# Graph network on one core: the bias of the last messages of two hops moved from DVE to POOL

**Profiler page.** How to read it: one execution, slowest core, us unless ns; L and a number is a source line. 1 busy time by engine, 2 the same in 40 slices (tenths; PEclk the granted TensorE clock), 3 DMA queues, 4 the chain that set the end, 5 groups by cost and what they waited for, 6 DMA issues and landing times. The chain is left out here.

```text
span 1885.8 us, 40567 instructions
## 1 busy us (share of the span) xinstructions
PE 1408.1 (75%) x10014; PEld 1282.0 (68%) x10014; DVE 1581.5 (84%) x6059; ACT 1343.1 (71%) x6481; POOL 1134.1 (60%) x1204
## 2 busy tenths in 40 slices
PE   1366888888887737688788878774158898888887
PEld 1256788888887637587777777764146787777776
DVE  5665999999996526589999999898259999999998
ACT  0489899999995336699999989986245565555551
POOL 3577777777740067777777766000477777777750
PEclk8578999999998957799999999998579999999999
DMA  2122333333331221134555545336324556655654
GB/s 57 41 60 75 90 105 107 105 107 107 104 87 51 73 66 54 53 95 113 145 150 143 141 135 146 91 105 181 94 75 131 155 158 161 162 157 154 164 145 130
DMA packets 302424, 211.00 MB, mean 112 GB/s; under 512 B 29448, under 2 KB 283207, under 8 KB 302167
## 3 DMA queue, kind: packets, MB, share of 16 engines
q1 hardware_dynamic: 264248, 130.25, 24.8%
q0 software_dynamic: 37920, 77.74, 15.3%
HBM read 130.62 MB, written 77.25 MB: 110 GB/s over the span
## 5 line engine op out<-in xcount | busy, mean ns | idle before, releaser
L2026 POOL DMA_INDIRECT ec_raw<-x,src_col x391 | 369.9, 946 | 280.9 <-issue 278.8
L1430 POOL DMA_INDIRECT eb_raw<-sums,src_col x391 | 376.5, 963 | 250.4 <-issue 233.7
L1430 POOL DMA_INDIRECT early_raw<-in_x,src_col x383 | 363.7, 950 | 127.3 <-issue 120.3
L2065 PE MATMUL ec_sum_ps<-ec_ring,ec_select 128*128 x1568 | 219.9, 290 | 47.1 <-DVE ec_stage L2215 37.1
L2065 PEld LDWEIGHTS ec_sum_ps<-ec_ring,ec_select 128*128 128x128 f32 x1568 | 196.7, 196 | 83.8 <-issue 77.2
L1482 PE MATMUL eb_sum_ps<-eb_ring,eb_select 128*128 x1568 | 219.4, 291 | 43.6 <-issue 31.3
L1482 PEld LDWEIGHTS eb_sum_ps<-eb_ring,eb_select 128*128 128x128 f32 x1568 | 199.5, 202 | 58.5 <-issue 55.2
L1482 PE MATMUL ea_sum_ps<-ea_ring,ea_select 128*128 x1568 | 208.0, 285 | 15.9 <-DVE ea_select L1832 6.1
L1482 PEld LDWEIGHTS ea_sum_ps<-ea_ring,ea_select 128*128 128x128 f32 x1568 | 194.6, 199 | 21.8 <-issue 20.2
L2099 ACT ACTIVATE ec_turned<-ec_turn_ps 128x512 f32<-128x512 f32 x98 | 58.5, 597 | 193.1 <-PE ec_turn_ps L2042 193.1
L1457 PE MATMUL ea_prod_ps<-w_t,ea_turned 128*128 128x129 f32 x784 | 122.6, 304 | 94.4 <-ACT ea_turned L1528 83.3
(11 more groups left out here) (322 smaller groups left out, 3992.8 us busy)
## 6 DMA issues: line engine op xcount, KB each, us to landing
sums<-ea_stage SPq DMA_DIRECT2D x98, 256.0 KB
x<-eb_stage SPq DMA_DIRECT2D x98, 256.0 KB
ec_stage<-x SPq DMA_DIRECT2D x196, 128.0 KB
eb_x_in<-in_x SPq DMA_DIRECT2D x97, 256.0 KB
out<-ec_stage SPq DMA_DIRECT2D x97, 256.0 KB
early_raw<-in_x,src_col POOLq DMA_INDIRECT x391, 2.4
eb_raw<-sums,src_col POOLq DMA_INDIRECT x391
ec_raw<-x,src_col POOLq DMA_INDIRECT x391
```

What stands on the lines that cost most here:

```text
L1430: nc.gpsimd.indirect_dma_start(out=raw[:, at * D:(at + 1) * D], out_offset=None, in_=source, in_offset=bass.IndirectOffsetOnAxis(ap=c.src_ ...
L2026: nc.gpsimd.indirect_dma_start(out=raw[:, at * D:(at + 1) * D], out_offset=None, in_=x2, in_offset=bass.IndirectOffsetOnAxis(ap=c.src_col[ ...
L2065: return pe.matmul(sum_ps[n % 2][:, r * D:(r + 1) * D], select[n % 2][:, 2 * r + j, :], ring[:, bass.ds(where, D)], **flags)
```

**Timings so far.**

| what | value |
|---|---|
| median of 3 runs | 1894.55 us (1888.82 to 1894.82) |
| the profiled execution | 1887.48 us, span 1885.8 us |
| busy share of the span | PE 75%, DVE 84%, ACT 71%, POOL 60% |
| 460 to 520 us (hop 1, gathers running), busy | PE 51.28, DVE 58.13, ACT 58.34, POOL 45.38 us |
| 580 to 640 us (hop 1, last quads), busy | PE 47.96, DVE 41.61, ACT 24.81, POOL 0 us |
| 1200 to 1300 us (hop 2, last quads), busy | PE 75.04, DVE 89.44, ACT 91.52, POOL 0 us |

**Reference program.**

```python
def hgcn_conv(x, src, dst, w, W, b):
    h = hyp_linear(x, W, b)                # product W x and bias, joined by mobius_add
    xt = logmap0(h)
    agg = segment_sum(w[:, None] * xt[src], dst, N)
    return hyp_act(proj(expmap0(agg)))
def mobius_add(x, y):
    x2, y2, xy = sum(x * x), sum(y * y), sum(x * y)
    num = (1 + 2 * xy + y2) * x + (1 - x2) * y
    den = 1 + 2 * xy + x2 * y2
    return num / clip(den, 1e-15)
...
h = relu(layernorm(x)); h = proj(expmap0(h))
h = hgcn_conv(h, src, dst, edge_weight, W1, b1)      # hop 1
x = x + hgcn_conv(h, src, dst, edge_weight, W2, b2)  # hop 2
```

**Change tried.** From quad 84 on (`POOLED`, the last two groups) DVE does not add the bias. POOL, after its last gather, makes for each quad the product of bias and factors in one of two buffers, one quad ahead within a group, and adds it to the four scaled tiles in one operation. TensorE waits for two semaphores in place of one.

```diff
+    POOLED = plan.begin[-2]
...
+    part = [sb(f"bias_part{i}", [P, 4 * D]) for i in range(2)]
...
+        def bias_part(p):
+            par, k = place(p)
+            pool.wait_ge(late_factors, plan.group[p] - plan.group[LATE] + 1)
+            at_least(pool, pooled_messages, p - POOLED - 1)
+            nc.gpsimd.tensor_tensor(tiles(part[p % 2][:, :]), under(c.bias[layer][:, :], 4), over(bias_facs[par][:, k:k + 4], D),
+                                    ALU.mult).then_inc(parted, 1)
+
+        for p in range(POOLED, NQ):
+            if p in plan.begin:
+                bias_part(p)
+            if p + 1 < NQ and p + 1 not in plan.begin:
+                bias_part(p + 1)
+            pool.wait_ge(late_scaled, p - LATE + 1)
+            pool.wait_ge(parted, p - POOLED + 1)
+            nc.gpsimd.tensor_tensor(ring_quad(p), ring_quad(p), part[p % 2][:, :], ALU.add).then_inc(pooled_messages, 1)
...
-            pe.wait_ge(messages, 4 * min(n + AHEAD + 1, NQ))
+            pe.wait_ge(messages, 4 * min(n + AHEAD + 1, POOLED))
+            at_least(pe, pooled_messages, min(n + AHEAD + 1, NQ) - POOLED)
...
+            by_dve = [p for p in back if p < POOLED]
...
             for r in range(4):
-                for p in back:
+                for p in by_dve:
                     add_bias(p, r)
                     meanwhile()
```

More of the change, by code:

```diff
@@ L1383, in fused_hop @@
     messages = sem("messages")
+    parted, pooled_messages = sem("parted"), sem("pooled_messages")
     selected = sem("selected")
```

**Forecast.** POOL was to bound the gathers; after them a ring of waits, then TensorE, bounds hop 1, and ACT is mostly busy in hop 2. Sum: 1894.55 - 5 (hop 1) - 4 (hop 2), about 1885 us; range 1876 to 1894.

**Outcome.** The kernel needs nearly the same time, 0.29% more.

The changed kernel takes 1895.28 us (median of 20 runs, 1891.74 to 1900.88) against 1889.78 us for the kernel before (20 runs): the ratio is 1.0029, with a 95% interval of 1.002 to 1.0038. It is slower by 5.5 us. The median of before that the forecast started from, 1894.55 us, came from three runs and was some 5 us high.

What follows compares the result with a forecast made beforehand.

Steps and rivals of the forecast that it cites:

- the two drains: Hops 1 and 2 after the last gather: the 14 quads of each where alone the change was said to act.
- The change takes the four bias additions, about 1.4 us a quad, or 19 us a hop, from DVE.: After the last gather, DVE loses four additions of 344 ns a quad, and its selection no longer stands behind them.
- With the product beside the ring except at the start of a group: After the last gather, POOL's product of bias and factors was put outside the ring, except when a group starts.
- the ring: Hop 1's pace-setting waits: TensorE multiplies, ACT scales, DVE adds bias and selects, TensorE takes the quad after next.
- One POOL addition in the ring, estimated at 0.6 to 1.1 us.: One 512-column POOL addition replaces DVE's four, estimated from a 524 ns fill; ring to shrink some 2 us per two quads.
- the forecast's slower case: A two-input POOL pass over 2 us makes POOL the ring: 28 quads, 0.5 us more each, about 1908 us; chance 0.10.
- "Some 5 us to gain" in hop 1: After hop 1's last gather TensorE bounds: 49 of 56 us working, about 11 idle before sums, perhaps 5 of that staying.
- 4 us to win in hop 2: ACT busy 91.5 of 100 us; winnable: about its 8.2 us of waits, part of TensorE's 11.2 for selections; taken as 4.
- run bunched, which costs a little of it: Last group's small chain steps, with fewer DVE operations to lie between, bunch and cost a little of hop 1's gain.
- While gathers run, POOL's own rate sets the pace.: Before the last gather ends, POOL bounds the kernel and the change adds nothing there.
- 3.1 us of TensorE work: One part of TensorE's 49 us of work in 56 us of hop 1 (30.8 + 15.1 + 3.1).
- 5 us of loads and branches: Part of TensorE's about 11 us idle before hop 1's sums: perhaps 5 us loading slot numbers and branches, which stays.

**Why the prediction was wrong.**

The forecast was a gain of 9 us; the kernel became 5.5 us slower. The main cause of the loss is that POOL's passes hold up DVE. In the changed kernel POOL makes 28 passes per hop, of 1.05 to 1.38 us on the mean of each kind, and DVE operations that begin during a pass and read two tensors of SBUF mostly wait until it ends. Over the two drains operations took 5.5 us (hop 1) and 16.1 us (hop 2) longer than usual, and nothing in the kernel before. With the bias left out on both engines the kernel was 0.13% faster than before; the changed kernel is 0.29% slower; so POOL's work costs 0.42%, about 8 us. The same passes beside the unchanged kernel, with nobody waiting for them, made it 0.66% slower, 12.5 us. With the products left out and only the additions kept, the loss was gone.

In hop 1 one step of the way to the end is seen: two steps of the last group's chain were held to 1.15 and 0.93 us, and ACT waited 2.37 us for the logarithm's input, with the next quad's scaling behind it. That wait was 0.67 us with no POOL work and 1.63 us with the additions alone; the drain of hop 1 took 109.4, 110.1 and 110.8 us in these three kernels. In hop 2 TensorE waits for DVE's selections, which stand in DVE's queue behind what is held up: the profile puts this wait at 7.5 us with no POOL work, 8.3 with the additions alone and 11.2 in the changed kernel, and the drain took 111.6, 113.9 and 117.7 us. What part of the loss each held operation caused was not shown.

The Trainium skill, in "SBUF — State Buffer", section "Who interferes with whom", says that DVE and GpSimd share one pair of SBUF ports as an exclusive lock. A DVE instruction with two SBUF inputs contends with a GpSimd instruction that reads SBUF and not with one that only writes; a tensor_scalar in a two-port mode contends with either. The traces agree: a POOL addition stretched the node finish (two SBUF inputs) from 0.34 to 1.36 us, a fill left it at 0.34 us and stretched a TENSOR_SCALAR to 1.05 us. (That this one ran in a two-port mode no trace shows.) The selection, one of whose inputs lies in PSUM, keeps its 1.48 us under POOL's passes.

The forecast's steps in turn:

- *"The change takes the four bias additions, about 1.4 us a quad, or 19 us a hop, from DVE."* This is the step that failed and decided the sign: it was read as DVE time won, and POOL's passes were put at nothing for DVE. Leaving out the bias altogether took 12.1 and 14.1 us from DVE's busy time in the two drains (173.7 us to 147.6). With POOL's 32 to 34 us of passes a hop DVE was busy 168.5 us, so that POOL took back about 21 of the 26 us.
- *"With the product beside the ring except at the start of a group"*, so that it was free. Not so: with the products left out and the additions kept, the ratio was 0.9998. The products alone cost about 6 us, though no engine on the ring waits for them as data except at a group's start; in the traces most of that is in hop 2 (117.68 us with them, 113.93 without).
- *One POOL addition in the ring, estimated at 0.6 to 1.1 us.* It took 1.27 us in hop 1 and 1.38 in hop 2, no shorter than DVE's four in a row (1.13 us). The ring was shortened only by the selection. POOL never became the bottleneck, as the forecast's slower case had it: product and addition together take 2.3 to 2.5 us of a quad's 4.
- *"Some 5 us to gain" in hop 1, since about 5 of TensorE's 11 us of idle time were loads of slot numbers and branches.* Nothing was won: even with no bias work anywhere the drain of hop 1 took 109.4 us against 108.7 before. There TensorE stands still for about 1 to 1.3 us after most of its second products (8 of the last 10), while it fetches the next sum's slot numbers. With those loads and their branch taken out as well, the last 16 quads of hop 1 took 2.81 us each in place of 3.83, and the kernel 0.9882 of before. With the bias gone, TensorE's own work and these loads were the bound of hop 1's drain, and about 1 us a quad of it was the loads.
- *4 us to win in hop 2, where ACT is busy most of the drain.* The size was right for a kernel without POOL's passes: there the drain of hop 2 was 3.3 us shorter (111.56 against 114.87 us). POOL's passes turned it into 2.8 us longer (117.68).
- *Chain steps of the last group "run bunched, which costs a little of it".* Putting the old places for them back did not help (ratio 1.0043, where the changed kernel has 1.0029).
- *While gathers run, POOL's own rate sets the pace.* The rows do not say so: from 460 to 520 us DVE and ACT are busy 58 of 60 us and POOL 45. Nothing in the sum hangs on it, since the change acts behind the last gather.

The forecast's 3.1 us of TensorE work, and 1.5 of its 5 us of loads and branches, come from a row of before that it did not show (580 to 636 us):

```profile
L1493 PE MATMUL ea_sum_ps<-ea_ring,ea_select 128*128 x13 | 3.1, 359 | 1.6 <-issue 1.5
```

The start hid part of the miss: 1894.55 us was the median of three runs, 1889.78 that of twenty. From the latter the same sum gives about 1881 us, 14 us under the measured time.

**What to carry to other kernels.**

Elementwise work moved from DVE to POOL is not work on a free engine. Here, while a POOL pass that read SBUF ran, most DVE operations with two SBUF inputs waited. So set POOL's whole time (here 32 to 34 us a hop) beside the DVE time taken away (here 12 to 14 us), and ask which chain of small DVE operations runs just then. A pass that nobody waits for can cost more than one on the ring (about 6 us for the products, about 2 for the additions). Where an engine's idle time is called issue, or a wait is named before it, look at what its queue does there: taking the loading of addresses off TensorE was worth about 20 us, taking the bias off both engines 2.5.

**What was not expected of the hardware.**

- A POOL fill, which reads nothing, still holds up a one-input DVE TENSOR_SCALAR in SBUF (0.17 us became 1.05 us), and what stands behind it on DVE. Fills of 1.03 us, 56 in all, made the kernel 0.32% slower, about 6 us, with 5.5 us of hold-ups in the trace; how one turns into the other stays open.
- Loading the places of a sum's messages and the branch behind it cost more than the gap of about 1.1 us that shows: taking both from the last 12 sums of each of two hops moved the kernel from 0.13% to 1.18% faster than before, about 20 us by the ratios and 15 us between the two traces. In the traces nearly all of it is hop 1: 16.3 us, or 1.4 us a sum. The drain of hop 2, where ACT is busy nearly throughout (105 of 112 us), did not shorten.
- POOL itself is held up as well: one addition in hop 2 took 1.66 us where 1.27 us is usual, while DVE was at work on SBUF operands.
